# Deep attention: P normalised and transposed on TensorE, V laid by DMA for products of 64 keys, a new order over four tiles

## The diff under test

P is divided by its sums on DVE as soon as ACT has made it, and is then transposed by PE in blocks of 128x128 into the score banks; ACT copies it from there. V is copied by ACT in two groups of heads, and ten DMA transfers a tile lay it so that a window and the one before it stand on 64 partitions. The product is taken with V as the stationary operand, 64 keys deep, and comes out already transposed, so that the turning of the output goes away. The sum of the rotated halves of q moves from DVE to POOL; the floor of the squared norms is a reduction over pairs instead of an elementwise maximum. All five engines get a new order in rounds, in which values and output projection of tile k - 1, scores of tile k, projections of tile k + 1 and keys of tile k + 2 stand together. The core of the diff (guards, semaphore names and unchanged helpers left out):

```diff
-        D_v = carve(2 * INNER).rearrange("p (u d) -> p u d", u=2)
-        D_vb = carve(2 * INNER).rearrange("p (u d) -> p u d", u=2)
+        D_v = carve(2 * INNER).rearrange("p (u g d) -> p u g d", u=2, g=2)
+        D_vw = carve(2 * NQ * 512).rearrange("p (u w d) -> p u w d", u=2, w=NQ)
         D_p = carve(INNER)
-        D_pT = carve(INNER).rearrange("p (e c w q) -> p e c w q", e=2, c=PAIRS, w=2)
-        D_o = carve(INNER)
-        D_oT = carve(INNER).rearrange("p (c t) -> p c t", c=PAIRS)
+        D_pT = carve(INNER).rearrange("p (e j q) -> p e j q", e=2, j=PAIRS // 2)
+        D_oT = carve(INNER).rearrange("p (g j t) -> p g j t", g=2, j=PAIRS // 2)
...
+        def rounds(step):
+
+            for k in range(-2, T + 1):
+                step(k)
...
-                for n in range(T):
+                def windows(n):
+
+                    if not inside(n):
+                        return
                     u = n % 2
-                    m = T * l + n
-                    sp.wait_ge(d_v, m + 1)
-                    sp.wait_ge(d_pv, 2 * m + 1)
-                    load(D_vb[WIN:P, u, :], D_v[0:P - WIN, u, :], d_vb)
-                    load(D_vb[0:WIN, 1 - u, :], D_v[P - WIN:P, u, :], d_vb)
+                    sp.wait_ge(d_v, T * l + n + 1)
+                    if n >= 2:
+                        sp.wait_ge(d_oT_ps, T * l + n - 1)
+                    for g in range(2):
+                        load(D_vw[64 * g + WIN:64 * g + 64, u, 0, :], D_v[0:WIN, u, g, :], d_vw[u])
+                        for w in range(1, NQ):
+                            load(D_vw[64 * g:64 * g + 64, u, w, :], D_v[WIN * (w - 1):WIN * (w + 1), u, g, :], d_vw[u])
+
+                def next_window(n):
+
+                    if not inside(n):
+                        return
+                    u = n % 2
+                    sp.wait_ge(d_v, T * l + n + 1)
+                    if n:
+                        sp.wait_ge(d_oT_ps, T * l + n)
+                    for g in range(2):
+                        load(D_vw[64 * g:64 * g + WIN, 1 - u, 0, :], D_v[P - WIN:P, u, g, :], d_vnext[u])
+
+                def step(k):
+                    next_window(k)
+                    windows(k + 1)
+
+                rounds(step)
...
+                def add_queries(n):
+                    if not inside(n):
+                        return
+                    pool.wait_ge(d_rot_q, T * l + n + 1)
+                    nc.gpsimd.tensor_tensor(out=D_qk[:, 0, :], in0=D_t1[:, 0, :], in1=D_t2[:, 0, :], op=ALU.add).then_inc(d_q, 1)
...
+                def step(k):
+                    add_keys(k + 1)
+                    add_queries(k + 1)
+                    copy_out(k - 1)
+                    norm_queries(k + 1)
+                    norm_keys(k + 2)
...
+                def turn_p(n, e):
+
+                    if not inside(n):
+                        return
+                    pe.wait_ge(d_scaled, 2 * (T * l + n) + e + 1)
+                    for j in range(PAIRS // 2):
+                        at = 512 * e + P * j
+                        ins = nc.tensor.transpose(ps[:, 6 + e, P * j:P * j + P], D_p[:, at:at + P], ident[:, :])
+                    ins.then_inc(d_pT_ps, 1)
...
+                def values(n):
+
+                    if not inside(n):
+                        return
                     m = T * l + n
-                    if part == 0:
-                        pe.wait_ge(d_pT, 2 * m + e + 1)
-                        if e == 0:
-                            pe.wait_ge(d_vb, 32 * (m + 1))
-                        apart(pe)
-                    for c in range(PAIRS // 2 * part, PAIRS // 2 * part + PAIRS // 2):
-                        h = 2 * c + e
+                    pe.wait_ge(d_pT, 2 * m + 2)
+                    pe.wait_ge(d_vw[n % 2], 64 * T * l + 128 * (n // 2 + 1))
+                    if n:
+                        pe.wait_ge(d_vnext[(n - 1) % 2], 16 * T * l + 32 * ((n - 1) // 2 + 1))
+                        pe.wait_ge(d_xT, m)
+                    if n + 1 < T:
+                        pe.wait_ge(d_v, m + 2)
+                    apart(pe)
+                    for j in range(PAIRS // 2):
...
-                            at = slice(WIN * w, WIN * w + WIN)
-                            for k, v in enumerate((D_vb, D_v)):
-                                ins = nc.tensor.matmul(ps[at, 6 + e, DH * c:DH * c + DH], D_pT[at, e, c, k, :],
-                                                       v[at, u, DH * h:DH * h + DH], start=(k == 0), stop=(k == 1))
-                    if part:
-                        ins.then_inc(d_pv, 1)
-
-                def turn_out(n):
-                    pe.wait_ge(d_o, T * l + n + 1)
-                    for c in range(PAIRS):
-                        ins = nc.tensor.transpose(banks(4, 2)[:, c * P:(c + 1) * P], D_o[:, c * P:(c + 1) * P], ident[:, :])
+                            for e in range(2):
+                                for g in range(2):
+                                    key = slice(64 * g, 64 * g + 64)
+                                    d = (2 * j + e) * DH
+                                    ins = nc.tensor.matmul(ps[64 * e:64 * e + 64, 4 + g, P * j + WIN * w:P * j + WIN * w + WIN],
+                                                           D_vw[key, n % 2, w, d:d + DH], D_pT[key, e, j, WIN * w:WIN * w + WIN],
+                                                           start=True, stop=True)
                     ins.then_inc(d_oT_ps, 1)
...
+                def step(k):
+
+                    scores(k, 0)
+                    project_queries(k + 1, 0)
+                    scores(k, 1)
+                    project_queries(k + 1, 1)
+                    values(k - 1)
+                    turn_keys(k + 1)
+                    turn_p(k, 0)
+                    project_out(k - 1)
+                    project_keys(k + 2, 0)
+                    turn_x(k - 1)
+                    project_keys(k + 2, 1)
+                    project_values(k + 1, 0)
+                    turn_queries(k + 1)
+                    turn_p(k, 1)
+                    project_values(k + 1, 1)
...
+                def keep_values(n):
+
+                    if not inside(n):
+                        return
                     m = T * l + n
-                    act.wait_ge(d_kT_ps, m + 1)
+                    act.wait_ge(d_v_ps, m + 1)
+                    if n >= 2:
+                        act.wait_ge(d_vw[n % 2], 64 * T * l + 128 * (n // 2))
+                        act.wait_ge(d_vnext[n % 2], 16 * T * l + 32 * (n // 2))
+                        apart(act)
+                    nc.scalar.copy(D_v[:, n % 2, :, :].rearrange("p g (j d) -> p g j d", j=PAIRS // 2),
+                                   banks(4, 2).rearrange("p (j g d) -> p g j d", j=PAIRS // 2, g=2)).then_inc(d_v, 1)
...
+                def keep_p(n, e):
+                    if not inside(n):
+                        return
+                    m = T * l + n
+                    act.wait_ge(d_pT_ps, 2 * m + e + 1)
+                    if n:
+                        act.wait_ge(d_oT_ps, m)
+                    nc.scalar.copy(D_pT[:, e, :, :].rearrange("p j q -> p (j q)"), ps[:, 6 + e, :]).then_inc(d_pT, 1)
...
+                def step(k):
+                    probabilities(k, 0)
+                    squares(0, k + 1, d_q_ps, d_sq_q)
+                    keep_out(k - 1)
+                    keep_keys(k + 1)
+                    probabilities(k, 1)
+                    squares(1, k + 2, d_k_ps, d_sq_k)
+                    keep_p(k, 0)
+                    keep_x(k - 1)
+                    keep_queries(k + 1)
+                    keep_p(k, 1)
+                    keep_values(k + 1)
...
-                    nc.vector.tensor_reduce(D_ssq[:, j, :], D_sq[:, j, :].rearrange("p (h d) -> p h d", h=HEADS), AX_X, ALU.add).then_inc(d_sum, 1)
-
-                    dve.wait_ge(d_sum, 2 * m + (2 - j))
-
-                    nc.vector.tensor_tensor(D_ssq[:, j, :], D_ssq[:, j, :], floor[:, :], ALU.max).then_inc(done, 1)
-
-                def keys(n):
-                    squared_norm(1, n, d_sq_k, d_ssq_k)
-                    rotate(1, n, d_rot_k)
-
-                def queries(n):
-                    squared_norm(0, n, d_sq_q, d_ssq_q)
-                    rotate(0, n, d_rot_q)
-
-                def add_queries(n):
-                    dve.wait_ge(d_rot_q, T * l + n + 1)
-                    nc.vector.tensor_tensor(D_qk[:, 0, :], D_t1[:, 0, :], D_t2[:, 0, :], ALU.add).then_inc(d_q, 1)
+                    nc.vector.tensor_reduce(floored[:, j, :, 0], D_sq[:, j, :].rearrange(heads, h=HEADS), AX_X, ALU.add).then_inc(d_sum_k if j else d_sum_q, 1)
+
+                    dve.wait_ge(d_sum_k if j else d_sum_q, m + 1)
+                    nc.vector.tensor_reduce(D_ssq[:, j, :], floored[:, j, :, :], AX_X, ALU.max).then_inc(done, 1)
...
+                def normalise(n, e):
+
+                    if not inside(n):
+                        return
                     m = T * l + n
```

(110 more changed lines are left out.)

251 lines of the change are left out of this document (93 added, 158 removed).

## What the kernel has to compute

```python
DIM, DEPTH, HEADS, DIM_HEAD, WINDOW, QK_SCALE = 128, 6, 16, 64, 32, 8.0

def local_attention(q, k, v):
    ...
    # each window of 32 queries sees the window before it and its own: 64 keys
    bk2, bv2 = (look(bk), look(bv))
    sim = jnp.einsum('bhwie,bhwje->bhwij', bq, bk2) * QK_SCALE
    sim = jnp.where(mask, -jnp.finfo(sim.dtype).max, sim)
    attn = jax.nn.softmax(sim, -1)
    out = jnp.einsum('bhwij,bhwje->bhwie', attn, bv2)
    return out.reshape(b, h, n, d)

def attn_layer(x, Wqkv, qs, ksc, Wo):
    qkv = x @ Wqkv
    ...
    q = l2norm(q) * qs
    k = l2norm(k) * ksc
    # rotary position tables are applied to q and k
    ...
    out = local_attention(q, k, v)
    return out.transpose(0, 2, 1, 3).reshape(b, n, INNER) @ Wo

for i in range(DEPTH):
    x = attn_layer(shift_tokens(x), Wqkv[i], q_scale[i], k_scale[i], Wo[i]) + x
    x = ffn_layer(shift_tokens(x), ln_g[i], ln_b[i], W1[i], b1[i], W2[i], b2[i]) + x
```

## Where the time went without the edit

| | |
|---|---|
| time, median of 3 | 6181.21 us (6179.16 to 6193.03) |
| profiled execution, its own time | 6177.86 us |
| its span, first to last instruction | 6176.1 us |
| PE busy | 5245.8 us, 85% of the span |
| DVE busy | 3873.2 us, 63% |
| ACT busy | 3212.9 us, 52% |
| POOL busy | 1801.5 us, 29% |
| mean granted clock of TensorE, share of full speed | 0.93 |
| DMA moved | 144.78 MB, mean 23 GB/s |

### Profiler output for the unedited kernel

How to read it: one execution, slowest core, us unless ns; L and a number is a source line. 1 busy time by engine, 2 the same in 40 slices (tenths; PEclk the granted TensorE clock), 3 DMA queues, 4 the chain that set the end, 5 groups by cost and what they waited for, 6 DMA issues and landing times.

```text
span 6176.1 us, 216239 instructions
## 1 busy us (share of the span) xinstructions
PE 5245.8 (85%) x94075; PEld 3810.3 (62%) x94075; DVE 3873.2 (63%) x6314; ACT 3212.9 (52%) x9540; POOL 1801.5 (29%) x1025
## 2 busy tenths in 40 slices
PE   6999987768888888888888887888888888888886
PEld 5777774446666566665666665666656666566664
DVE  3444446567676577775777756777657676576775
ACT  3444433345555455554655545555555555455552
POOL 0000000033333333332333323333233333333332
PEclk9999998989999999999999999999999999999998
DMA  1000000010000000000000001000000001000001
GB/s 44 0 0 0 0 14 0 0 32 27 27 27 27 29 27 27 27 27 26 27 27 27 26 26 30 27 27 27 30 23 27 27 27 37 16 27 27 27 27 45
DMA packets 69375, 144.78 MB, mean 23 GB/s; under 512 B 16604, under 2 KB 40864, under 8 KB 67360
## 3 DMA queue, kind: packets, MB, share of 16 engines
q1 hardware_dynamic: 68512, 131.95, 7.3%
HBM read 27.06 MB, written 4.19 MB: 5 GB/s over the span
## 4 chain that ended last, share of the span: by engine, by line
DVE 32%; PE 24%; issue 14%; ACT 13%; POOL 0%; ACTq 0%; DVEq 0%; DMA 0%; POOLq 0%; SPq 0%
ACT arena L1128 9%; PE ps L936 8%; DVE arena L1218 7%; DVE arena L1213 7%; DVE arena L1211 4%; DVE arena L1212 4%; PE ps L951 3%; ACT arena L1106 3%; PE ps L977 3%; DVE arena L1241 3%; DVE arena L1248 2%; PE ps L1088 2%; PE ps L1073 2%; PE ps L1074 2%; ACT arena L1118 1%
## 5 line engine op out<-in xcount | busy, mean ns | idle before, releaser
L1128 ACT ACTIVATE arena<-ps,arena 128x64 f32<-128x64 f32 x3072 | 1202.6, 433 | 264.1 <-DVE arena L1252 264.1
L929 PE MATMUL ps<-Wqkv,XS 128*128 128x512 f32 x2304 | 1207.5, 635 | 25.3 <-DVEq L136 22.5
L936 PE MATMUL ps<-ident,arena 128*128 128x128 f32 x3072 | 576.0, 357 | 509.3 <-DVE arena L1241 504.7
L969 PEld LDWEIGHTS ps<-arena 32*32 32x32 f32 x49152 | 766.1, 105 | 349.6 <-issue 347.5
L969 PE MATMUL ps<-arena 32*32 32x64 f32 x49152 | 860.0, 217 | 69.7 <-DVE arena L1258 34.9
L1248 DVE TENSOR_REDUCE arena<-ps 128x8 f32<-128x512 f32 x384 | 265.6, 692 | 977.8 <-PE ps L951 977.8
L936 PEld LDWEIGHTS ps<-ident,arena 128*128 128x128 f32 x3072 | 484.8, 185 | 570.7 <-DVE arena L1241 539.5
L865 POOL COPY X<-arena 128x128 f32<-128x128 f32 x192 | 55.6, 290 | 2537.8 <-DVE arena L1278 2537.8
L1128 ACT ACTIVATION_READ_ACCUMULATOR arena<-ps,arena 128x1 f32 x3072 | 716.7, 233 | 0.0
L1116 ACT COPY arena<-ps 128x1024 f32<-128x1024 f32 x192 | 194.6, 1013 | 976.4 <-PE ps L936 976.4
L855 POOL TENSOR_TENSOR arena<-arena,half 128x16 f32<-128x16 f32 x192 | 556.8, 2900 | 157.8 <-DVE arena L1222 157.8
(11 more groups left out here) (184 smaller groups left out, 8096.6 us busy)
## 6 DMA issues: line engine op xcount, KB each, us to landing
arena<-arena SPq DMA_DIRECT2D x192, 384.0 KB, 3.5
arena<-arena SPq DMA_DIRECT2D x192, 128.0 KB, 3.4
Wqkv<-in_L_ffn_Wqkv SPq DMA_DIRECT2D x7, 1536.0 KB, 6.5
Wo<-in_L_ffn_Wo SPq DMA_DIRECT2D x7, 512.0 KB, 6.9
X<-in_L_attn_x SPq DMA_DIRECT2D x4, 512.0 KB, 6.2
out_x<-X SPq DMA_DIRECT2D x8, 256.0 KB, 2.3
out_x<-arena SPq DMA_DIRECT2D x8, 256.0 KB, 2.3
W<-in_L_ffn_W SPq DMA_DIRECT2D x6, 341.0 KB
```

Source lines behind the costliest of these rows:

```text
L929: ins = nc.tensor.matmul(ps[:, 2 * j + c, :], XS[:, n * P:n * P + P], Wqkv[:, at], start=True, stop=True)
L936: ins = nc.tensor.transpose(banks(2 * j, 2)[:, c * P:(c + 1) * P], D_qk[:, j, c * P:(c + 1) * P], ident[:, :])
L969: ins = nc.tensor.matmul(ps[at, 6 + e, DH * c:DH * c + DH], D_pT[at, e, c, k, :], v[at, u, DH * h:DH * h + DH], start=(k == 0), stop=(k == 1))
L1128: ins = nc.scalar.activation(D_p[:, 64 * at:64 * at + 64], ps[:, 6 + e, 64 * c:64 * c + 64], ACT.Exp, bias=D_bias[:, at:at + 1], scale=D_r ...
```

## Timing with the edit

The kernel now needs 17.0% less time.

The changed kernel takes 5125.69 us (median of 4 runs, 5120.76 to 5156.16) where the kernel before takes 6186.59 us; the ratio on record, over the runs of both kernels, is 0.8296, with a 95% interval from 0.8267 to 0.8325 (the two medians give 0.8285). The gain is 1061 us, the forecast was 580 (5600 us, 5420 to 5840). The profiled execution of after, the slowest of its runs, took 5156.16 us, its span 5154.4 us.

The account below looks back on a forecast made before the run. TensorE was taken to bound the attention: 2.2 us less work and gaps down from 2.6 to 1.5 us save 3.3 us a tile, 630 us over 192 tiles; less some 50 us for the pipeline, 6181 - 580 = 5600 us, range 5420 to 5840.

Parts of the forecast that it names:

- TensorE bounds the attention, and the records of the product are on its path: Attention: TensorE busy 44.02 of 50 us; the old product's 256 records cost 4.4 us a tile on its path.
- the new product issues at 17 ns a record, 128 of them in 2.2 us: Product of P and V: its 128 new records were expected to issue as fast as the score product's.
- The rival, blocks of 64x64 that don't overlap four at a time: New product: 128 records take 7.8 us instead of 4.4, kernel near 6620 us; chance of slower 0.06.
- TensorE's work falls by 2.2 us a tile, the product's share alone: Attention tile: halved product records save 2.2 us of about 18.8 us work; transposes of P for output turning are even.
- 1.5 of 2.6 us of gaps would remain: TensorE's gaps per attention tile: other tiles' work fills them while P is normalised and turned, leaving about 1.5 us.
- a tile took 21.4 us: Attention before the change: 439 TensorE records a tile, 1026 in the 50 us stretch, so about 21.4 us a tile.
- the deeper pipeline costs some 50 us: Pipeline filling and draining, six times in the kernel: some 50 us taken back from the gain.
- the extra copies on ScalarE and the moved addition on GpSimd would not become the limit: Attention tile: ScalarE gains about 1.0 us, to about 14.5; GpSimd takes VectorE's 1.21 us addition of q; neither limits.
- records cost their issue time, 17 ns each, and nothing else: Follow-up forecast for the product issued twice in the new order: 128 added records cost 2.07 us a tile, 400 us.

## Looking back

### Why the prediction was right in its direction and wrong in its size

**The main cause of the outcome** is that the new order takes away TensorE's wait for the scaled keys and the slow clock behind it, and that only then do the 128 fewer matmul records of the product shorten the time. A tile became 5.8 us shorter: 2.0 us of standing still, some 1.0 us of the clock behind the wait, 2.3 us of the product, and 0.5 us that no line shows by itself. Neither half does it alone. With half of the product left out of the old order the kernel took 6258 us, 68 more than before. With the product issued twice in the new order it took 5944 us, only 246 less than before, as stops for late instructions and the slow stretches behind them cost it some 420 (an estimate: 819 us more than the change, less 400 for the added records). The change, with both, took 5126 us, 1061 less.

**That TensorE bounds the attention, and the records of the product are on its path: right in the new order, wrong in the old.** Before, TensorE was busy 87% of the attention (593.84 of 684 us), but what set the pace was a loop through VectorE: TensorE waited 80.1 us in 31 tiles for the scaled keys. Taking work off it there only made the wait longer, 4.2 us a tile in place of 2.6, and in the tile looked at left the clock at 0.50 in the transposes behind it. A high busy share did not mean that less work would save time.

**That the new product issues at 17 ns a record, 128 of them in 2.2 us: right.** It took 69.2 us for 31 tiles. The rival, blocks of 64x64 that don't overlap four at a time, did not come about.

**That TensorE's work falls by 2.2 us a tile, the product's share alone: the term that was mis-sized.** The work fell from 19.16 to 15.37 us a tile, by 3.8. The product gave 2.3 of it. Some 1.0 came from the clock, which the sum left out, and 0.5 stays unassigned. Before, the wait in one tile was followed by 4.8 us at a granted clock of 0.64, a mix of the levels of 1.2 and 2.4 GHz, and 16 transposes took 3.63 us there against 2.13 at 1.00 after; over the layer they took 94.8 us before and 69.7 after, 0.8 us a tile. The mean granted clock over the layer rose from 0.93 to 0.97. That the clock belongs to the waits was shown by putting them back into the changed kernel without any work for TensorE. With the keys scaled three instructions of VectorE later, it waited 0.72 us a tile and the kernel lost 144 us, just the wait, with the clock at 1.00. With the scaling another 1.2 us later, it waited 1.6 us a tile, and the kernel lost 472 us, 0.9 us a tile more than the waits; in one such tile the output projection behind the wait took 3.48 us at 0.51 against 1.95. "TensorE: Matmul & The Clock Gate" in the Trainium skill, Part 1, says that the slow clock is the default and that activity lifts it; these rows agree, with 0.50 to 0.64 behind longer waits and 1.00 in a stream without them.

**That 1.5 of 2.6 us of gaps would remain, since other work covers the normalising and turning of P: mis-sized, and for the wrong wait.** 2.9 us were there, counted over a layer, and 0.89 remained. Of the 90 us that TensorE stood still in 31 tiles before, 80.1 were the wait for the scaled keys and 3.6 a wait for the transposed P. The wait for the keys now occurs only while the pipeline fills.

**That a tile took 21.4 us: too short.** It was worked out from the records in one stretch of 50 us; from the scaling of the keys of tile 0 to that of tile 31 it was 22.06 us. Of the 0.7 us, 0.3 are gaps, which the sum could not take away; the other 0.4 are work and stand on both sides of the change.

Together the work, 1.6 us more than forecast, and the gaps, 0.9 us more, are the 2.5 us a tile between the 3.3 us forecast and the 5.8 us measured, 480 us in 192 tiles.

**That the deeper pipeline costs some 50 us: near.** It is some 65 us in the profiled executions, by the time between the layers. That the extra copies on ScalarE and the moved addition on GpSimd would not become the limit held too: ScalarE is busy 421.90 of 504 us, GpSimd 332.44.

**That records cost their issue time, 17 ns each, and nothing else: wrong in the new order.** Issuing the product twice cost 819 us, where 128 records of 17 ns are 400 us. TensorE then stood still 1.8 us a tile inside the product, with nothing in the profile to wait for, and ran slowly behind it. With the V transfers cut from 233 to 47 MB in all the doubling still cost 781 us, and split into two runs with a projection between, 829; so neither the transfers nor the length of the run is the cause. The number of records alone isn't either: the kernel before has as many, and its product stopped 2.0 us in 17 tiles. What TensorE lacks in these stops are its instructions. The profile's instruction queue moved 703 packets with the product twice and 511 with it once, 192 more or one a tile, of 11.52 MB / 703 = 16 kB each. Each of 140 such stops in the traces ends 1.2 to 1.6 us after one of these packets has landed. In these stretches no two packets start less than 3.2 us apart, while 128 records, one packet's worth, issue in 2.07 us. It is the times that show this; no run changed how instructions arrive. "Runtime: NRT & Kernel Launch" in the Trainium skill, section "Instruction fetch mechanics", says that instructions come in blocks of 16 KiB while the engine works, and that this is mostly hidden. The size agrees with the packets here. The hiding does not hold where short records stand close: the stops are 0.4 us a tile in the change and 1.8 us with the product twice.

### What to carry to other kernels

Before pricing work that is taken off the busiest engine, look whether that engine waits in every round for the same thing: as long as it does, less work only makes the wait longer, and here even the kernel slower. Order and work should then be changed together. The price of a wait on TensorE can be the wait and a slow stretch behind it: 2.46 us a tile for 1.6 us of waiting here, but 0.75 for 0.72 where no wait was longer than 1.2 us. Where many short matmuls stand close, look whether stops without a wait follow the packets of the instruction queue. Time a loop from one of its instructions to the same one many rounds later, rather than by counting records in a short stretch.

### What the runs showed of the hardware that had not been expected

- The slow clock doesn't follow from the length of a pause alone: waits of 1.2 us were followed by 1.00, and so were three of eleven waits of 2.3 us or more with the keys scaled later still, while a stop of 1.1 us inside a product of 256 records was followed by 9.5 us at 0.53.
- It can come late: behind one wait of 2.4 us, eight transposes still took 1.09 us, and only the 16 records of the output projection behind them took 3.48 us at 0.51 in place of 1.95.
- Close streams of 17 ns records can outrun their instructions: TensorE stood still 12.0 us in 31 tiles with 128 records in the product, and 33.1 us in some 19 tiles with 256, in the same order, and each of the 140 stops counted in all traces ended 1.2 to 1.6 us after a 16 kB packet of the instruction queue had landed.
- The floor of the squared norms, as an elementwise maximum of 16 columns, took 0.80 us on the mean and up to 1.46 us on VectorE; as a reduction over pairs it takes 0.19 us. In the kernel before, one took 0.17 us while GpSimd stood still, and one took 1.46 us and ended as an addition on GpSimd ended (2330.59 and 2330.56 us). What the exchange is worth alone no run shows.
